# Cross attention's maxima: two pieces of the first two pairs joined by a difference, its positive part and one VectorE instruction a head

## The chip, the cores and the metric

The kernel runs on the 8 cores of one Trainium2 chip, two cores to each of the 4 batches. Each core computes 128 of the 256 rows of its batch and doesn't talk to the others. The metric is device time in microseconds of the slowest core.

## The reference, cut to what matters

One decoder layer, pre-normalized: self attention with a pruned context, cross attention over 1601 context rows, and a mixture of experts.

```python
x = x + self_attention(layernorm(x))
# cross attention: 16 heads of 8 channels, 1601 keys
q, k, v = proj(layernorm(x), Wq, bq), proj(ctx, Wk, bk), proj(ctx, Wv, bv)
scores = einsum('bhqd,bhkd->bhqk', q, k) / sqrt(8)
x = x + (softmax(scores) @ v) @ Wo.T + bo
x = x + mixture_of_experts(layernorm(x))
```

The softmax of cross attention is taken less the largest score of its row. The kernel gets that maximum from a pass of its own over the scores, and this pass is what the change touches.

## The kernel before

**Tiles.** The 16 heads of cross attention go in 8 pairs. `Kx` holds the keys of a pair as bf16 terms on 2 x 64 partitions (a head on each half, `SIDE` = 64 rows), `Qx` the queries of a pair in the same layout. A matmul over 64 rows gives one head's scores; the two halves of the array work side by side.

**The maxima.** Queries lie on the partitions, keys along the free axis. The 1601 keys are cut into 4 pieces of 401 (`PIECE`, neighbours overlap by one key). A *set* is one piece of one pair: two matmuls (`max_set`, L839) into two of the four banks of `p_mx`, and one VectorE reduction over both heads (`take_set`, L1357) into `set_max`. Sets alternate between banks 2, 3 and 0, 1; so TensorE makes set n only when VectorE has taken set n - 2 (`set_taken`). After the fourth set of a pair VectorE joins the four values (L1363, `xmax_joined`), GpSimd writes the maximum in two bf16 terms into `q2_terms` (L525, L527, `xmax_ready`), and TensorE turns the pair's rows once more, with the maxima in them (`max_rows`, L849); ScalarE keeps them as `Qm` (`keep_rows`, L1138).

**The loop.** 8 pairs by 4 steps (`PLAN`): TensorE makes the scores of a step with keys on the partitions (L859), ScalarE takes the exponential (L1154, L1157), TensorE sums values (`sums`, L911). Each step also issues one set, `SETS_AHEAD` = 7 sets ahead of the scores. In the third step of a pair stands `max_rows` of the next pair. The score banks are `p_s0`, `p_s1` and `p_w`; `p_y` holds the sums.

**Ahead of the loop.** ScalarE spreads the terms of the queries into `q2_terms` (`spread`, L1113: the first pair's channels apart, then three instructions for the rest, `q2_spread`). TensorE stacks the queries of pair 0 (L823), VectorE copies them to `Qx` (L1352), and the sets of pair 0 begin. The queries of pairs 1 to 7 are stacked after the third spread (`q2_spread` 5), and ScalarE copies them to `Qx` (`keep_queries`, L1130, `qx_act`). Between the sets TensorE does dummy matmuls of 512 columns (`keep_warm`, L551). All engines run their own instructions in the order written.

Of the kernel before, what the change touches and what calls it, by code (L numbers as in the profile page):

```python
# [18 lines left out]
P = 128  # L19
# [147 lines left out]
def build(nc, x3, ctxT, w_all, cols, row_bias, masks, out):  # L167
    with ExitStack() as ctx:
# [177 lines left out]
        set_made, set_taken = sem("set_made"), sem("set_taken")  # L346
        xmax_joined, xmax_step, xmax_ready = (sem(n) for n in ("xmax_joined", "xmax_step", "xmax_ready"))
# [199 lines left out]
        def _(pe):  # L547
# [280 lines left out]
            def max_set(idx):  # L828

                p, u = divmod(idx, SETS)  # L830
                if idx == 0:
                    pe.wait_ge(qx_dve, 1)
                elif u == 0:
                    pe.wait_ge(qx_act, stack_of(p))
                if idx >= 2:
                    pe.wait_ge(set_taken, idx - 1)
                for s in range(2):
                    rows = slice(s * SIDE, (s + 1) * SIDE)
                    mm = pe.matmul(p_mx[:, 2 - 2 * (idx % 2) + s, 0:PIECE], Qx[rows, p, :],  # L839
                                   Kx[rows, p, PIECE_AT[u]:PIECE_AT[u] + PIECE], start=True, stop=True)  # L840
                mm.then_inc(set_made, 1)
# [49 lines left out]
            def sums(n):  # L891
# [5 lines left out]
                elif part == 2 and n == STEPS * LAST:  # L897
                    pe.wait_ge(set_taken, NP * SETS)
# [38 lines left out]
            max_set(3)  # L937
            pe.wait_ge(vx_kept, len(VGROUPS))
            for idx in range(SETS, SETS_AHEAD - 1):
                keep_warm(p_s0, 2)  # L940
                max_set(idx)
            keep_warm(p_s0, 2)
            max_rows(0)
            max_set(SETS_AHEAD - 1)
            for n in range(len(PLAN)):
# [9 lines left out]
                if n + SETS_AHEAD < NP * SETS:  # L955
                    max_set(n + SETS_AHEAD)
# [244 lines left out]
        def _(dve):  # L1201
# [346 lines left out]
```

## Time and profile before

| | us |
|---|---|
| three runs | 92.66, 93.63, 94.83 (median 93.63) |
| the profiled execution | 93.08 |
| its span on the slowest core (core 7) | 91.3 |
| spans of the other cores | 90.1 to 90.9 |

Some 1.8 us of an execution lie outside the span of instructions. The granted TensorE clock is 1.00 of full speed on seven cores and 0.999 on one. Over the span TensorE is busy 89%, VectorE 74%, ScalarE 57% and GpSimd 25%. All times below are of core 7, counted from the start of its span: the sets of maxima begin at 38.5 us, the loop at 44.0, and the last set is taken at 70.8. In rows of the trace a matmul's own length is longer than the distance to the next one, as they are pipelined; the same holds for VectorE and ScalarE by 0.1 us or so.

### The profile page before, as it was taken

Reading aid. Unit: us, or ns where it says so; the run is one execution under the profiler, and the core shown is the slowest. Engines: PE = TensorE matmul, PEld = TensorE weight load, DVE = VectorE, ACT = ScalarE, POOL = GpSimd, SP = SyncE. Lnnn points to the kernel's source line nnn. Section 1 sums busy time; section 2 is a strip of 40 time slices with the busy share of each in tenths; the row PEclk is TensorE's granted clock in tenths of the full one; section 3 lists DMA queues with packets and bytes.
Section 4 is the critical chain, followed back from the end, with each engine's and each line's share of the span. In section 5 each row is a group of like instructions: output and inputs, shape, how many; then the busy total and the mean of one; then the engine's idle time right before and its main releaser. Section 6 shows DMA issues by size and latency. Waiting matters only on the chain.

```text
span 91.3 us, 2679 instructions; the slowest of 8 cores (90.1 to 91.3 us)
## 1 busy us (share of the span) xinstructions
PE 81.6 (89%) x1073; PEld 49.6 (54%) x1073; DVE 67.3 (74%) x184; ACT 51.9 (57%) x116; POOL 22.7 (25%) x63
## 2 busy tenths in 40 slices
PE   5989599999999999789879999998999899988990
PEld 1315354374464789432336676665667586655470
DVE  5547899959969653599999999999999402267841
ACT  4025119930164224952587999999789959202850
POOL 6348799920000002601251601101010100003000
DMA  1879920568999998000000000000000000000001
GB/s 35 128 179 271 322 83 0 201 175 203 286 206 295 207 179 290 24 0 0 4 0 11 0 7 0 7 0 0 7 0 7 0 0 0 7 0 0 4 0 29
DMA packets 3308, 7.22 MB, mean 79 GB/s; under 512 B 480, under 2 KB 1504, under 8 KB 3296
## 3 DMA queue, kind: packets, MB, share of 16 engines
q1 hardware_dynamic: 2720, 5.82, 24.3%
q10 hardware_dynamic: 576, 1.24, 5.8%
q8 instruction: 8, 0.13, 0.6%
q14 instruction: 4, 0.03, 0.2%
HBM read 5.76 MB, written 1.30 MB: 77 GB/s over the span
## 4 chain that ended last, share of the span: by engine, by line
PE 61%; DVE 21%; ACT 5%; issue 5%; DMA 3%; POOL 2%; DVEq 0%; POOLq 0%
PE p_y L911 13%; DVE set_max L1357 10%; PE p_sc L859 10%; PE p_mx L839 4%; PE p_mx L608 4%; PE p_mx L571 3%; ACT k_part L1052 3%; DMA xin<-in_x 3%; PE p_mx L922 2%; PE p_mx L629 2%; POOL rstd L459 1%; ACT probs L1154 1%; PE p_mx L652 1%; PE p_sc L1014 1%; PE p_sc L849 1%
## 5 line engine op out<-in xcount | busy, mean ns | idle before, releaser
L1357 DVE TENSOR_REDUCE set_max<-p_mx 128x2 f32<-128x802 f32 x32 | 30.2, 987 | 0.9 <-PE p_mx L839 0.5
L1154 ACT ACTIVATE probs<-p_sc 128x512 f32<-128x512 f32 x48 | 26.8, 595 | 3.5 <-PE p_sc L859 2.6
L859 PE MATMUL p_sc<-Qm,Kx 64*128 64x128 bf16 (+1 forms) x208 | 13.9, 219 | 1.1 <-ACT probs L1154 0.9
L911 PE MATMUL p_y<-probs,Vx 128*32 128x128 f32 (+1 forms) x392 | 14.3, 270 | 0.0
L839 PE MATMUL p_mx<-Kx,Qx 64*128 64x401 bf16 x64 | 11.9, 334 | 1.4 <-DVE set_max L1357 0.6
L859 PEld LDWEIGHTS p_sc<-Qm,Kx 64*128 64x128 bf16 (+1 forms) x208 | 8.5, 94 | 7.0 <-ACT probs L1154 3.4
L911 PEld LDWEIGHTS p_y<-probs,Vx 128*32 128x32 f32 (+1 forms) x392 | 9.4, 109 | 2.6 <-ACT probs L1154 0.9
L525 POOL CAST q_terms<-xmax 128x2 bf16<-128x2 f32 x8 | 1.5, 192 | 26.7 <-DVE xmax L1363 26.7
L1052 ACT ACTIVATE k_part<-p_mx,col 128x1024 bf16<-128x1024 f32 (+1 forms) x6 | 5.2, 928 | 3.7 <-PE p_mx L571 3.6
L551 PE MATMUL p_mx<-warm 128*128 128x512 bf16 x14 | 5.7, 553 | 1.0 <-DVE warm L1218 1.0
L1277 DVE CUSTOM_DVE_ANT_0 raw<-p_mx,penalty 128x256 f32<-128x256 f32 x16 | 5.7, 420 | 0.9 <-PE p_mx L608 0.9
L839 PEld LDWEIGHTS p_mx<-Kx,Qx 64*128 64x128 bf16 x64 | 3.7, 96 | 3.4 <-DVE set_max L1357 2.2
L551 PE MATMUL p_sc<-warm 128*128 128x512 bf16 x16 | 4.6, 381 | 0.0
L505 POOL TENSOR_TENSOR rstd<-var,minus_half 128x1 f32<-128x1 f32 x1 | 0.6, 560 | 16.1 <-ACT square L1104 16.1
L1368 DVE COPY yT<-p_y 128x512 f32<-128x512 f32 (+1 forms) x2 | 1.2, 620 | 4.2 <-PE p_y L911 4.2
L608 PE MATMUL p_mx<-k_sb,q_head 32*128 32x256 f32 x32 | 3.9, 398 | 0.2 <-ACT k_part L1052 0.2
L571 PE MATMUL p_mx<-ctx_sb,w 128*128 128x512 f32 (+1 forms) x8 | 3.1, 516 | 0.9 <-issue 0.9
L551 PEld LDWEIGHTS p_mx<-warm 128*128 128x128 bf16 x14 | 1.8, 134 | 3.4 <-issue 2.2
L608 PEld LDWEIGHTS p_mx<-k_sb,q_head 32*128 32x128 f32 x32 | 2.7, 184 | 1.6 <-issue 1.6
L1080 ACT ACTIVATE sminT<-p_mx 16x128 bf16<-16x128 f32 x1 | 0.3, 266 | 5.7 <-PE p_mx L708 5.7
L1138 ACT ACTIVATE Qm<-p_sc 128x128 bf16<-128x128 f32 x8 | 2.2, 274 | 2.1 <-PE p_sc L849 2.1
L542 POOL TENSOR_TENSOR rstd<-var,minus_half 128x1 f32<-128x1 f32 x1 | 0.6, 573 | 10.7 <-DVE var L1407 10.7
(266 smaller groups left out, 157.0 us busy)
## 6 DMA issues: line engine op xcount, KB each, us to landing
scr_k<-k_part SPq DMA_DIRECT2D x3, 400.2 KB, 2.7
Kx<-scr_k ACTq DMA_DIRECT2D x3, 400.2 KB, 8.7
Kx<-scr_k SPq DMA_DIRECT2D x3, 400.2 KB, 10.1
w<-in_w_all SPq DMA_DIRECT2D x1, 960.0 KB, 11.5
ctx_sb<-in_ctxT SPq DMA_DIRECT2D x1, 512.0 KB, 8.2
mask<-in_masks SPq DMA_DIRECT2D x1, 358.0 KB, 6.0
rowb<-in_row_bias SPq DMA_DIRECT2D x1, 324.0 KB, 8.9
ctx_sb<-in_ctxT SPq DMA_DIRECT2D x1, 288.5 KB, 8.5
```

Source lines behind the costliest of these rows:

```text
L551: pe.matmul(bank, warm[:], warm[:].unsqueeze(1).to_broadcast([P, QUAD, P]), start=True, stop=True)
L571: pe.matmul(p_mx[:, i, 0:n], w[:, W_XK:W_XK + C], ctx_sb[:, k0:k0 + n], start=True, stop=True).then_inc(kx_made, 1)
L608: mm = pe.matmul(raw_bank[g][:, s * T:(s + 1) * T], q_head[rows, 2 * half + s, :], k_sb[rows, :], start=True, stop=True)
L629: mm = pe.matmul(vx_bank[n][0:rows, i * C:(i + 1) * C], ctx_sb[:, c * P:c * P + rows], w[:, W_XV:W_XV + C], start=True, stop=True)
L839: mm = pe.matmul(p_mx[:, 2 - 2 * (idx % 2) + s, 0:PIECE], Qx[rows, p, :], Kx[rows, p, PIECE_AT[u]:PIECE_AT[u] + PIECE], start=True, stop=True)
L859: return pe.matmul(sc_bank(unit(n, s))[0:keys, c0:c0 + OWN], Kx[rows, p, c * P:c * P + keys], Qm[rows, p, :], start=True, stop=True)
L911: mm = pe.matmul(y_bank[part][tile0:tile0 + VCOLS, y0 + q0:y0 + q0 + width], Vx[0:rows, v0:v0 + VCOLS], probs[0:rows, (2 * n + s) % PROBS, ...
L1052: nc.scalar.activation(k_part[:, part, k0:k1], p_mx[:].rearrange("p b n -> p (b n)")[:, k0:k1], ACT.Identity, bias=col[:, B_XK:B_XK + 1]). ...
L1138: nc.scalar.activation(Qm[:, p, :], sc_bank(rows_unit(p))[:, 0:OWN], ACT.Copy).then_inc(bank_done, 1)
L1154: nc.scalar.activation(probs[0:rows, e + s, 0:width], sc_bank(unit(n, s))[0:rows, 0:width], ACT.Exp).then_inc(bank_done, 1)
L1277: nc.vector.tensor_tensor_reduce(raw[:, h, :], raw_bank[pair % QUAD][:, s * T:(s + 1) * T], penalty[:], 1.0, HUGE, ALU.add, ALU.min, smin[ ...
L1357: nc.vector.tensor_reduce(set_max[:, p % 2, :, u:u + 1], p_mx[:, 2 - 2 * (idx % 2):4 - 2 * (idx % 2), 0:PIECE], AX.X, ALU.max).then_inc(se ...
```

## The change

For pairs 0 and 1 (`ASIDE` = 2) pieces 0 and 3 are no longer reduced one by one. TensorE makes the scores of piece 0 and, into the same banks, adds the scores of piece 3 with negated queries (`Qneg`): their difference. ScalarE keeps its positive part (`keep_aside`) in SBUF as `aside`. TensorE makes piece 3 as a set of its own, and VectorE adds `aside` to it and takes the maximum, in one two-input instruction a head: s3 + max(s0 - s3, 0) is the larger of the two. `SETS_AHEAD` becomes 8.

```diff
+ASIDE = 2
+TAKEN_SETS = [(p, u) for p in range(NP) for u in range(SETS) if u or p >= ASIDE]
-SETS_AHEAD = SETS + 3
+SETS_AHEAD = SETS + 4
...
@@ TensorE
+            def max_aside(p, banks):
+                max_piece(p, 0, banks)
+                pe.wait_ge(q_negated, p + 1)
+                max_piece(p, SETS - 1, banks, Qneg, False).then_inc(aside_made, 1)
...
-            max_set(0)
-            pe.wait_ge(vx_kept, 3)
-            max_set(1)
-            keep_warm(p_s1, 2)
-            max_set(2)
+            max_set(0, 1)
+            pe.wait_ge(vx_kept, len(VGROUPS))
+            max_set(0, 2)
+            max_aside(0, (p_s0, p_y))
+            max_set(0, 3)
             pe.wait_ge(q2_spread, 5)
             pe.wait_ge(x1_ready, 1)
             stack_queries(1)
             stack_queries(2)
-            max_set(3)
-            pe.wait_ge(vx_kept, len(VGROUPS))
-            for idx in range(SETS, SETS_AHEAD - 1):
+            pe.wait_ge(aside_kept, 2)
+            max_aside(1, (p_w, p_y))
+            for u in range(1, 3):
                 keep_warm(p_s0, 2)
-                max_set(idx)
+                max_set(1, u)
             keep_warm(p_s0, 2)
             max_rows(0)
-            max_set(SETS_AHEAD - 1)
+            max_set(1, 3)
+            pe.wait_ge(aside_kept, 4)
...
@@ ScalarE
+            def keep_aside(p, banks):
+                act.wait_ge(aside_made, p + 1)
+                for s in range(2):
+                    nc.scalar.activation(aside[:, p, s], banks[s][:, 0:PIECE], ACT.Relu).then_inc(aside_kept, 1)
+            def negate_queries(p):
+                nc.scalar.activation(Qneg[:, p], Qx[:, p], ACT.Copy, scale=-1.0).then_inc(q_negated, 1)
...
@@ VectorE, take_set
+                if p < ASIDE and u == SETS - 1:
+                    for s in range(2):
+                        dve.wait_ge(aside_kept, 2 * p + s + 1)
+                        nc.vector.tensor_tensor_reduce(both_pieces[:, s], p_mx[:, b + s, 0:PIECE], aside[:, p, s], 1.0, -HUGE,
+                                                       ALU.add, ALU.max, set_max[:, p % 2, s, u:u + 1]).then_inc(set_taken, 1)
```

How the instructions move, at three places. First TensorE, from the first set up to the rows of pair 0, before (L839 is a set, L823 the stacking, L551 a dummy, L849 the rows):

```order
L839 MATMUL p_mx<-Kx,Qx 128x401 x4
L551 MATMUL p_sc<-warm 128x512 x2
L839 MATMUL p_mx<-Kx,Qx 128x401 x2
L823 MATMUL p_sc<-ident_bf,q_terms 128x128 x7
L839 MATMUL p_mx<-Kx,Qx 128x401 x2
L551 MATMUL p_sc<-warm 128x512 x2
L839 MATMUL p_mx<-Kx,Qx 128x401 x2
L551 MATMUL p_sc<-warm 128x512 x2
L839 MATMUL p_mx<-Kx,Qx 128x401 x2
L551 MATMUL p_sc<-warm 128x512 x2
L849 MATMUL p_sc<-ident_bf,q_terms 128x128
```

The same stretch of TensorE in the change, up to the dummies ahead of the first set of pair 1 (L857 is a piece, L844 the stacking, L572 a dummy):

```order
L857 MATMUL p_mx<-Kx,Qx 128x401 x4
L857 MATMUL p_sc<-Kx,Qx 128x401
L857 MATMUL p_y<-Kx,Qx 128x401
L857 MATMUL p_sc<-Kx,Qneg 128x401
L857 MATMUL p_y<-Kx,Qneg 128x401
L857 MATMUL p_mx<-Kx,Qx 128x401 x2
L844 MATMUL p_sc<-ident_bf,q_terms 128x128 x7
L857 MATMUL p_sc<-Kx,Qx 128x401
L857 MATMUL p_y<-Kx,Qx 128x401
L857 MATMUL p_sc<-Kx,Qneg 128x401
L857 MATMUL p_y<-Kx,Qneg 128x401
L572 MATMUL p_sc<-warm 128x512 x2
```

The matmuls into `p_sc` and `p_y` are the two asides. The second stands ahead of both first sets of pair 1, behind the stacking, and needs the copied and negated queries of pair 1.

Second ScalarE, from the second half of the query spreads up to the first copy of the rows, before:

```order
L1113 ACTIVATE q_terms<-q_part 128x16x2
L1059 ACTIVATE Vx<-p_sc 128x64x8
L1113 ACTIVATE q_terms<-q_part 128x112x3
L1113 ACTIVATE q_terms<-q_part 128x112x2
L1113 ACTIVATE q_terms<-q_part 128x112
L1130 ACTIVATE Qx<-p_sc 128x384
L1130 ACTIVATE Qx<-p_sc 128x512
L1138 ACTIVATE Qm<-p_sc 128x128
```

And in the change (L1146 spreads, L1163 negates, L1160 takes the positive part, L1177 copies the stacked queries):

```order
L1146 ACTIVATE q_terms<-q_part 128x112x3
L1163 ACTIVATE Qneg<-Qx 128x128
L1146 ACTIVATE q_terms<-q_part 128x112x2
L1160 ACTIVATE aside<-p_sc 128x401
L1160 ACTIVATE aside<-p_y 128x401
L1146 ACTIVATE q_terms<-q_part 128x112
L1177 ACTIVATE Qx<-p_sc 128x384
L1163 ACTIVATE Qneg<-Qx 128x128
L1177 ACTIVATE Qx<-p_sc 128x512
L1160 ACTIVATE aside<-p_sc 128x401
L1160 ACTIVATE aside<-p_y 128x401
L1188 ACTIVATE Qm<-p_sc 128x128
```

The third spread, for which the stacking waits, now stands behind the first two positive parts, which wait for TensorE; the copy of the rows stands behind the last two.

Third VectorE, the first two pairs, before:

```order
L1352 CAST Qx<-p_y 128x128
L1357 TENSOR_REDUCE set_max<-p_mx 128x2 x4
L1363 TENSOR_REDUCE xmax<-set_max 128x2
L1357 TENSOR_REDUCE set_max<-p_mx 128x2 x4
L1363 TENSOR_REDUCE xmax<-set_max 128x2
```

And the first pair in the change (L1412 is the two-input instruction and the reading of its result):

```order
L1402 CAST Qx<-p_y 128x128
L1415 TENSOR_REDUCE set_max<-p_mx 128x2 x2
L1412 ISA both_pieces,set_max<-p_mx,aside 128x401
L1412 ISA set_max 128x1
L1412 ISA both_pieces,set_max<-p_mx,aside 128x401
L1412 ISA set_max 128x1
L1421 TENSOR_REDUCE xmax<-set_max 128x2
```

Of four reductions over both heads two are left, and two instructions over one head each stand behind them.

## Rows read from the trace of the kernel before

**Rows 1.** The page's chain of waits, by line, share of the span.

```profile
PE p_y L911 13%; DVE set_max L1357 10%; PE p_sc L859 10%; PE p_mx L839 4%; PE p_mx L608 4%; PE p_mx L571 3%; ACT k_part L1052 3%; DMA xin<-in_x 3%; PE p_mx L922 2%; PE p_mx L629 2%; POOL rstd L459 1%; ACT probs L1154 1%; PE p_mx L652 1%; PE p_sc L1014 1%; PE p_sc L849 1%
```

**Rows 2.** Busy time by stretch, before the loop and in it; first the columns.

```profile
core 7: us, PE busy (x) PEld busy (x) DVE busy (x) ACT busy (x) POOL busy (x), PEclk, DMA share, GB/s
38.40:41.80 3.40, 2.78 (x19) 0.96 (x19) 2.88 (x4) 2.10 (x5) 0.00 (x0) 1.00 0.00 0
50.80:54.80 4.00, 4.00 (x100) 2.69 (x93) 3.81 (x6) 3.73 (x9) 1.47 (x4) 1.00 0.02 4
```

**Rows 3.** Timeline of VectorE: start us, us, instruction [idle before, releaser].

```profile
38.09 0.29 DVE L1352 CAST Qx<-p_y 128x128 bf16<-128x128 f32 x1 [0.41 <-PE p_y L823]
38.91 3.69 DVE L1357 TENSOR_REDUCE set_max<-p_mx 128x2 f32<-128x802 f32 x4 [0.53 <-PE p_mx L839]
42.64 0.16 DVE L1363 TENSOR_REDUCE xmax<-set_max 128x2 f32<-128x8 f32 x1
42.72 3.68 DVE L1357 TENSOR_REDUCE set_max<-p_mx 128x2 f32<-128x802 f32 x4
46.44 0.16 DVE L1363 TENSOR_REDUCE xmax<-set_max 128x2 f32<-128x8 f32 x1
```

**Rows 4.** Timeline of TensorE, 38 to 47.3 us.

```profile
38.53 0.52 PE L839 MATMUL p_mx<-Kx,Qx 64*128 64x401 bf16 x4 [0.47 <-DVE Qx L1352]
...
40.24 0.56 PE L823 MATMUL p_sc<-ident_bf,q_terms 128*128 128x128 bf16 x7
...
41.86 0.35 PE L839 MATMUL p_mx<-Kx,Qx 64*128 64x401 bf16 x2
...
44.00 0.41 PE L859 MATMUL p_sc<-Qm,Kx 64*128 64x128 bf16 x8
44.66 0.34 PE L839 MATMUL p_mx<-Kx,Qx 64*128 64x401 bf16 x2 [0.26 <-DVE set_max L1357]
...
45.48 0.40 PE L859 MATMUL p_sc<-Qm,Kx 64*128 64x128 bf16 x8
...
46.57 0.40 PE L859 MATMUL p_sc<-Qm,Kx 64*128 64x128 bf16 x8 [0.52 <-ACT probs L1154]
...
47.20 0.23 PE L849 MATMUL p_sc<-ident_bf,q_terms 128*128 128x128 bf16 x1
```

**Rows 5.** Timeline of TensorE, in the loop and near its end.

```profile
50.84 0.40 PE L859 MATMUL p_sc<-Qm,Kx 64*128 64x128 bf16 x8
...
54.80 0.40 PE L859 MATMUL p_sc<-Qm,Kx 64*128 64x128 bf16 x8
...
71.11 0.40 PE L859 MATMUL p_sc<-Qm,Kx 64*128 64x128 bf16 x8
71.69 0.22 PE L849 MATMUL p_sc<-ident_bf,q_terms 128*128 128x128 bf16 x1 [0.18 <-POOL q_terms L527]
```

**Rows 6.** Timeline of VectorE in self attention: the two-input instruction (16 of them).

```profile
20.25 0.42 DVE L1277 CUSTOM_DVE_ANT_0 raw<-p_mx,penalty 128x256 f32<-128x256 f32 x1
20.60 0.08 DVE L1277 DVE_READ_ACCUMULATOR2_ANT smin<- 128x1 f32 x1
20.60 0.42 DVE L1277 CUSTOM_DVE_ANT_0 raw<-p_mx,penalty 128x256 f32<-128x256 f32 x1
```

**Rows 7.** Timeline of ScalarE, 38.5 to 46 us.

```profile
38.58 0.38 ACT L1113 ACTIVATE q_terms<-q_part 128x224 bf16<-128x224 bf16 x1
38.84 0.68 ACT L1113 ACTIVATE q_terms<-q_part 128x112 bf16<-128x112 bf16 x1
...
43.67 0.28 ACT L1138 ACTIVATE Qm<-p_sc 128x128 bf16<-128x128 f32 x1 [2.07 <-PE p_sc L849]
44.43 1.09 ACT L1154 ACTIVATE probs<-p_sc 128x512 f32<-128x512 f32 x2 [0.48 <-PE p_sc L859]
```

**Rows 8.** Line 1130 alone: durations in ns min/median/max, first and last start.

```profile
L1130 ACT ACTIVATE Qx<-p_sc x2: 490/541/592, 40.6 to 41.0; 128x384 bf16<-128x384 f32 x1, 128x512 bf16<-128x512 f32 x1
```

**Rows 9.** Timeline of GpSimd: the second of its two steps for pair 0.

```profile
43.14 0.20 POOL L527 TENSOR_TENSOR q_terms<-xmax,q_terms 128x2 bf16<-128x2 f32 x1
```

More of the change, by code:

```diff
@@ L115, with set_at, taken @@
 SETS = 4
-SETS_AHEAD = SETS + 3
+ASIDE = 2
+TAKEN_SETS = [(p, u) for p in range(NP) for u in range(SETS) if u or p >= ASIDE]
+def set_at(p, u):
+    return TAKEN_SETS.index((p, u))
+def taken(at):
+    return at + 1 + sum(p < ASIDE and u == SETS - 1 for p, u in TAKEN_SETS[:at + 1])
+ALL_TAKEN = taken(len(TAKEN_SETS) - 1)
+SETS_AHEAD = SETS + 4
 CENTRE_AFTER = NP * SETS - 1
@@ L226, in build @@
         raw = sb("raw", [P, H, T])
+        both_pieces = sb("both_pieces", [P, 2, PIECE])
+        Qneg = sb("Qneg", [P, ASIDE, OWN], BF16)
         smin = sb("smin", [P, H])
@@ L826, in stack_queries, with max_piece, max_set @@
                 mm.then_inc(qx_made, 1)
-            def max_set(idx):
-                p, u = divmod(idx, SETS)
-                if idx == 0:
+            def max_piece(p, u, banks, queries=Qx, start=True):
+                if p == 0:
                     pe.wait_ge(qx_dve, 1)
-                elif u == 0:
+                else:
                     pe.wait_ge(qx_act, stack_of(p))
-                if idx >= 2:
-                    pe.wait_ge(set_taken, idx - 1)
                 for s in range(2):
                     rows = slice(s * SIDE, (s + 1) * SIDE)
-                    mm = pe.matmul(p_mx[:, 2 - 2 * (idx % 2) + s, 0:PIECE], Qx[rows, p, :],
-                                   Kx[rows, p, PIECE_AT[u]:PIECE_AT[u] + PIECE], start=True, stop=True)
-                mm.then_inc(set_made, 1)
+                    mm = pe.matmul(banks[s][:, 0:PIECE], queries[rows, p, :], Kx[rows, p, PIECE_AT[u]:PIECE_AT[u] + PIECE],
+                                   start=start, stop=True, skip_group_check=True)
+                return mm
+            def max_aside(p, banks):
+                max_piece(p, 0, banks)
+                pe.wait_ge(q_negated, p + 1)
+                max_piece(p, SETS - 1, banks, Qneg, False).then_inc(aside_made, 1)
+            def max_set(p, u):
+                at = set_at(p, u)
+                if at >= 2:
+                    pe.wait_ge(set_taken, taken(at - 2))
+                b = 2 - 2 * (at % 2)
+                max_piece(p, u, (p_mx[:, b], p_mx[:, b + 1])).then_inc(set_made, 1)
             def max_rows(p):
@@ L1122, in _ @@
             keep_values(3)
-            for part in range(3):
+            def keep_aside(p, banks):
[4 more added lines that the diff above has]
+                nc.scalar.activation(Qneg[:, p], Qx[:, p], ACT.Copy, scale=-1.0).then_inc(q_negated, 1)
+            for part in range(3):
+                if part == 1:
+                    act.wait_ge(qx_dve, 1)
+                    negate_queries(0)
+                if part == 2:
+                    keep_aside(0, (p_s0, p_y))
                 act.wait_ge(q2_rest, (1, 3, 4)[part])
@@ L1369, in keep_sums @@
                                       y_bank[part][:, 0:len(pairs) * OWN]).then_inc(yT_kept, 1)
-            for idx in range(NP * SETS):
-                take_set(idx)
+            for p, u in TAKEN_SETS:
+                take_set(p, u)
+                idx = p * SETS + u
                 if idx == KEEP_AFTER:
```

28 lines of the change are left out of this document (18 added, 10 removed).

## The prediction

> **What bounds the kernel now.** I read the chain of waits first [rows 1]. It names two lines of cross attention at its head: the value sums on TensorE (L911, 13%) and the maxima on VectorE (L1357, 10%). The next view tells which of them ends last, and where: busy time by stretch [rows 2]. From 50.8 to 54.8 us TensorE is busy 4.00 of 4.00 us and VectorE 3.81; from 38.4 to 41.8 us TensorE is busy 2.78 of 3.40 and VectorE 2.88. So there are two stages. In the loop TensorE has no room, and VectorE runs just behind it. Ahead of the loop TensorE waits.
>
> The third view is the two engines in order of time. VectorE takes a set of maxima (two heads by 401 keys, 802 numbers) in 0.99 us, and four of them in 3.69: they start 0.90 apart, since (3.69 - 0.99) / 3 = 0.90 [rows 3]. With its join a pair of heads takes 3.80 us of VectorE (from the join at 42.64 to that at 46.44). On TensorE the third scores of one pair and of the next start at 50.84 and 54.80 [rows 5]: 3.96 us a pair, 0.16 more than VectorE needs. So 1 us less of VectorE inside the loop is worth nothing there. It is worth something only where TensorE waits for VectorE, and there are three such places: the set at 44.66 (0.26 us idle before it) and the maxima's rows of pair 1 at 47.20 [rows 4], and the rows of pair 7 at 71.69 (0.18 us) [rows 5]. The rows of a pair need the joined maxima and GpSimd's two small steps, which end 0.70 us after the join starts (42.64 to 43.34) [rows 3, 9].
>
> **What is taken off VectorE.** Pieces 0 and 3 of pairs 0 and 1 leave the plain reduction: four sets at 0.90. In come four two-input instructions of 401 numbers. The nearest row is the same instruction over 256 numbers with a PSUM and an SBUF input: 0.42 us, and the next starts 0.35 after it [rows 6]. The slope to the plain set is (0.90 - 0.35) / (802 - 256) = 1.0 ns a number, so 401 numbers start 0.35 + 0.145 = 0.495 apart. A pair then saves 1.80 - 0.99 = 0.81 us, two pairs 1.62. Bounds: 0 (if a two-input number cost as much as two of the plain set, 0.90) and 1.62.
>
> **What is put on ScalarE and TensorE, and where.** TensorE gets four pairs of matmuls for four taken away, and loses one dummy pair; one pair is 0.17 us of issue (four matmuls in 0.52, of which 0.34 is the last one's own length [rows 4]). That is nearly nothing in sum. ScalarE gets two negations and four positive parts. A copy of 384 and of 512 numbers out of PSUM takes 0.49 and 0.59, and the two start 0.4 apart (40.6 and 41.0) [rows 8]; so 401 numbers come to 0.50, with the next 0.40 behind. A negation of 128 numbers lies between 0.28 (the copy of 128) and 0.38 (224 bf16 numbers) [rows 7]; I take 0.30. Together 4 x 0.40 + 2 x 0.20 = 2.0 us in a stretch where ScalarE waits anyway: nothing in sum too. What counts is the order, as these steps now stand one behind another ahead of the first scores. I walk it in the clock of the trace of before.
>
> ScalarE negates from 38.58 (where its second spread stood [rows 7]) to 38.88. TensorE starts on new weights 0.15 after they are made (38.38 to 38.53 [rows 3, 4]), so the negated piece runs 39.03 to 39.37. The positive parts run 39.41 and 39.81 to 40.31. Only now comes the third spread, the one that took 0.68 [rows 7]: from 40.21 to 40.89. The queries of pairs 1 to 7 can be stacked at 41.03, where they were at 40.24: **0.79 late**. VectorE meanwhile ends pair 0 early: 38.91 + 2 x 0.90, two at 0.495, then the join at 41.83 where it was at 42.64.
>
> But its next set must now wait. The stacked queries are copied by ScalarE 41.41 to 41.90 and negated to 42.25; TensorE does piece 0 at 42.05 and piece 3 with the negated queries at 42.40; two dummies (0.45) follow, and the first set of pair 1 at 43.02, where it was at 41.86. VectorE takes it at 43.40, where it took it at 42.72, after **1.5 us of waiting** (41.91 to 43.40). It takes the two plain sets and the two new instructions of pair 1 and joins at 43.40 + 1.80 + 0.99 + 0.12 = 46.3, where it was at 46.44; the 0.12 is the reading of the result, 0.08, and a short wait [rows 6]. Of the 1.62 us saved 0.15 is left.
>
> TensorE goes on: dummies, second set 43.64, dummies, the rows of pair 0 at 44.26, the copy by ScalarE 0.27 behind it and 0.28 long, the first scores at **44.84** (before 44.00). Part of that is won back, as the set at 44.66 and the dummies behind it had waited. The set of pair 2 waits for VectorE until 45.32, so the second scores start at 46.14 (before 45.48); the third wait for ScalarE, whose exponentials start 0.43 after the scores (44.43 behind 44.00) and take 0.60 [rows 7]: 46.14 + 1.04 + 0.05 = 47.23 (before 46.57). The rows of pair 1 then follow 0.50 behind (a set and its issue), at 47.73, since their maxima have been there since 47.0; before, they waited until 47.20. The loop is **0.53 late**.
>
> **What comes back at the end.** Pairs 0 and 1 have two sets fewer, and the sets are issued eight steps ahead and not seven. So step 24 has no set any more (0.17), and the maxima of pair 7 are there in time: its rows could follow the scores of 71.11 by 0.33, at 71.44 and not 71.69 [rows 5]. That is 0.42 at most. But ScalarE has little room in the loop, 3.73 of 4.00 us [rows 2], and would be the next to be late, so I take 0.30.
>
> **The sum.** 0.53 - 0.30 = +0.23 us: 93.08 (the profiled execution) becomes 93.3. The median of the runs of before is 93.63, 0.55 above that execution, which would make it 93.9. I write 93.6, between them. Bounds of the terms: the late start is between -0.13 (nothing late, and the wait for GpSimd at 47.20 gone) and +0.90 (positive parts at 0.59 and negations at 0.38, each on the path); the end gives back 0 to 0.42. So the profiled execution lies between 92.5 and 94.0.
>
> A rule that speaks against the change: the Trainium skill, "ScalarE: Activation LUTs", section on rules for kernel authors, gives relu to VectorE, not to ScalarE. By the rows of this case four more passes of VectorE over 401 numbers at 0.495 would be 1.98 us, more than the 1.62 saved. By that rule the change would leave VectorE 0.36 us more work, so here the positive part belongs where it is put.
>
> **The rivals.**
> 1. *The late start doesn't come, the gain stays small.* The third spread took 0.68 with 112 numbers, while the one before took 0.38 with 224 [rows 7]; if that was no cost of its own, the stack is 0.30 to 0.40 less late and the end gives 0.42: 93.08 - 0.1 to - 0.5, some 92.8. Against it: nothing in the rows says that it waited for anything.
> 2. *VectorE was the true bound.* Then its whole saving shows: 93.08 - 1.62 = 91.5. For it: VectorE is busy 3.8 of 4.0 us all through the loop. Against it: TensorE shows 4.00 of 4.00, and no wait for VectorE longer than 0.2 us after 45 us. Faster by over 2% only on top of a low run.
> 3. *TensorE falls to 1.2 GHz.* This is the case on the slower side, and its place is 39.4 to 42.6 us. There TensorE now has one set, seven short stacking matmuls and two asides: by my walk some 1.7 us busy of 3.4, where before it was 2.78 of 3.40 at a granted clock of 1.00 [rows 2]. A core whose clock is granted at 1.2 GHz there enters the loop slow, and the loop has no room: a pair of 3.96 us would take up to 7.9. Half a pair to one pair at that level is +2 to +4: 95.3 to 97.3. It decides if one core of eight falls, as the slowest core is the time. For it: the dummies taken out and the waits put in. Against it: no wait of my walk in this stretch is longer than 0.7 us, and none of the waits before it has cost the clock anything. The Trainium skill, "TensorE: Matmul & The Clock Gate", section on the HAM clock gate, says that the throttled level is the default and that activity releases it; the trace shows 1.00 all along and so never the other level.
>
> **How the numbers follow.** The forecast, within 93.0 to 94.2, has 0.58; rival 1 has 0.27; rival 2 has 0.03; rival 3 has 0.12. About 2% (1.9 us) is what a measurement of this kernel can tell from no change, as its runs lie between 92.66 and 94.83. The forecast and rival 1 are both within 2%: 0.85. Slower by over 2% is rival 3: 0.12. Faster is rival 2: 0.03. The range that holds 8 in 10 is 92.5 (rival 1 with a run as low as the lowest) to 95.2 (the late start at its upper bound, from the highest run nearly).
>
> **What would show it.** VectorE idle for 1 to 1.5 us behind the join of pair 0; the new instructions starting 0.5 apart; the stacking at 41.0 and not 40.2; the first scores 0.5 to 0.9 late; a pair in the loop still 3.96 us; no wait before the rows of pair 7. It is wrong if the first set of pair 1 is taken as soon as pair 0 is joined, if pairs in the loop get shorter than 3.9 us, or if a core shows a granted clock under 1.0 after 42 us.

## The result, and the profile after

The changed kernel takes **95.57 us** (median of 4 runs, 95.31 to 97.62); the kernel before, timed beside it, 93.66 us (92.66 to 94.83). The ratio is 1.0234 with an interval of 1.0165 to 1.0304: **slower** than before, though the interval doesn't settle whether by 2% or more; the median lies outside the range of the prediction (92.5 to 95.2). Ratios, here and below, leave out the executions in a second, slower state (cores of a die over 1% longer at a lower granted clock, or the whole over 1.5% above the fastest of its kernel), so they can differ from the quotient of the medians. The profiled execution took 95.69 us, against 93.08 before.

The view by core shows first that the eight cores no longer agree (span from the first to the last instruction, and mean granted TensorE clock):

```profile
core 1: 91.2 us, clock 1.000
...
core 4: 91.3 us, clock 1.000
core 5: 92.7 us, clock 0.982
core 6: 92.1 us, clock 0.981
core 7: 93.9 us, clock 0.964
```

Before, the spans were 90.1 to 91.3 us with no clock under 0.999. So there are two losses: one on the cores that kept the clock, and a second one on those that did not. The page of the slowest core shows where the second lies (span of 93.9 us in 40 slices; each digit of PEclk is the granted clock in tenths):

```profile
PE   5989899999999998569979999999899999987990
...
PEclk9999999999999999965589999999999999999999
```

and the busy time by stretch of the same core, with the columns first:

```profile
core 7: us, PE busy (x) PEld busy (x) DVE busy (x) ACT busy (x) POOL busy (x), PEclk, DMA share, GB/s
38.40:41.80 3.40, 1.72 (x17) 0.73 (x13) 2.90 (x7) 2.65 (x7) 0.32 (x2) 0.85 0.00 0
40.00:42.00 2.00, 1.24 (x11) 0.63 (x11) 1.30 (x6) 1.53 (x4) 0.52 (x3) 0.70 0.00 0
42.00:44.00 2.00, 2.00 (x8) 0.37 (x6) 0.37 (x1) 0.91 (x3) 0.40 (x2) 0.50 0.02 4
44.00:46.00 2.00, 2.00 (x7) 0.39 (x5) 1.57 (x2) 0.00 (x0) 0.00 (x0) 0.50 0.00 0
46.00:48.00 2.00, 1.99 (x15) 0.72 (x14) 1.44 (x7) 1.12 (x3) 0.09 (x1) 0.60 0.00 0
50.80:54.80 4.00, 4.00 (x92) 2.65 (x91) 3.79 (x5) 3.47 (x9) 1.54 (x4) 1.00 0.02 4
```

From 38.4 to 41.8 us TensorE is busy 1.72 of 3.40 us, where it was 2.78 [rows 2]. The granted clock is at 0.50, the 1.2 GHz level, from 40.8 us on and until 47.6: the last row but one has 0.60 on average from 46 to 48. The two kernels' first sets start at different times, 38.53 and 37.88 on core 7; over 3.40 us laid at the same distance from the first set TensorE was busy 2.78 us on every core of before and 1.76 to 1.77 on those cores of after whose clock held.

For the first loss, core 1 is the one to read, as its clock stays at 1.00. All times below are counted from the first set of maxima on TensorE of the same core (38.53 in [rows 4], on core 7; 37.56 here), because this start differs by up to 1 us between cores at full clock. VectorE of core 1, in order of time (start, length, instruction, idle before and releaser), answers to [rows 3]:

```profile
40.86 0.16 DVE L1421 TENSOR_REDUCE xmax<-set_max 128x2 f32<-128x6 f32 x1
42.46 1.90 DVE L1415 TENSOR_REDUCE set_max<-p_mx 128x2 f32<-128x802 f32 x2 [1.45 <-PE p_mx L857]
44.27 0.57 DVE L1412 CUSTOM_DVE_ANT_0 both_pieces<-p_mx,aside 128x401 f32<-128x401 f32 x1
44.76 0.08 DVE L1412 DVE_READ_ACCUMULATOR2_ANT set_max<- 128x1 f32 x1
44.76 0.57 DVE L1412 CUSTOM_DVE_ANT_0 both_pieces<-p_mx,aside 128x401 f32<-128x401 f32 x1
...
45.38 0.16 DVE L1421 TENSOR_REDUCE xmax<-set_max 128x2 f32<-128x6 f32 x1
```

The new instructions start 0.49 apart, and VectorE saves its 0.8 us a pair. Between the two pairs it is idle for 1.45 us. ScalarE and TensorE of core 1 say what it waits for, and answer to [rows 7] and [rows 4]:

```profile
38.45 0.51 ACT L1160 ACTIVATE aside<-p_sc 128x401 f32<-128x401 f32 x1 [0.28 <-PE p_y L857]
38.85 0.50 ACT L1160 ACTIVATE aside<-p_y 128x401 f32<-128x401 f32 x1
39.24 0.70 ACT L1146 ACTIVATE q_terms<-q_part 128x112 bf16<-128x112 bf16 x1
40.38 0.49 ACT L1177 ACTIVATE Qx<-p_sc 128x384 bf16<-128x384 f32 x1 [0.43 <-PE p_sc L844]
```

```profile
37.56 0.52 PE L857 MATMUL p_mx<-Kx,Qx 64*128 64x401 bf16 x4 [0.47 <-DVE Qx L1402]
...
40.00 0.56 PE L844 MATMUL p_sc<-ident_bf,q_terms 128*128 128x128 bf16 x7 [0.66 <-ACT q_terms L1146]
41.01 0.33 PE L857 MATMUL p_sc<-Kx,Qx 64*128 64x401 bf16 x1 [0.45 <-ACT Qx L1177]
...
41.54 0.61 PE L572 MATMUL p_sc<-warm 128*128 128x512 bf16 x2
42.08 0.34 PE L857 MATMUL p_mx<-Kx,Qx 64*128 64x401 bf16 x2
42.35 0.60 PE L572 MATMUL p_sc<-warm 128*128 128x512 bf16 x2
42.89 0.34 PE L857 MATMUL p_mx<-Kx,Qx 64*128 64x401 bf16 x2
...
44.29 0.41 PE L891 MATMUL p_sc<-Qm,Kx 64*128 64x128 bf16 x8 [0.18 <-ACT Qm L1188]
...
47.02 0.22 PE L881 MATMUL p_sc<-ident_bf,q_terms 128*128 128x128 bf16 x1
```

The chain is the one the prediction walked: the third spread stands behind the two positive parts and ends at 39.94, the stacking starts at 40.00 (2.44 behind the first set, before 1.71), then come the copy, the second aside, two dummies, and only then the first set of pair 1. On core 7 the same dummies and sets run at the lower clock:

```profile
42.11 1.03 PE L572 MATMUL p_sc<-warm 128*128 128x512 bf16 x2
43.08 0.52 PE L857 MATMUL p_mx<-Kx,Qx 64*128 64x401 bf16 x2
43.53 1.04 PE L572 MATMUL p_sc<-warm 128*128 128x512 bf16 x2
44.49 0.51 PE L857 MATMUL p_mx<-Kx,Qx 64*128 64x401 bf16 x2
```

Two dummies and a set take 1.41 us (43.08 to 44.49) there, and 0.81 on core 1 (42.08 to 42.89). In us behind the core's own first set, read off such timelines of TensorE:

| | first scores | rows of pair 1 | a pair in the loop | rows of pair 7 | end |
|---|---|---|---|---|---|
| before, core 1 | 5.47 | 8.67 | 3.96 | 33.02 | 52.65 |
| after, core 1 (clock 1.000) | 6.73 | 9.46 | 4.02 | 34.03 | 53.64 |
| after, core 7 (0.964) | 8.66 | 11.83 | 4.02 | 36.42 | 56.02 |

So core 1 lost 0.99 us: 0.79 up to the rows of pair 1, 0.22 from there to the rows of pair 7, and 0.02 came back behind them. Core 7 lost 3.27 (it ended at 52.75 before), of which 2.4 came with the clock, and 1.93 of these (8.66 against 6.73) ahead of the first scores; as its first set came 0.65 us earlier than before (37.88 against 38.53), its span grew by 2.6 (91.3 to 93.9), which is the 2.61 of the profiled execution.

### The profile page after: what moved, and what is told of

The parts are those of the page before. It is cut to its first block, busy times and chain, and to the rows that moved or that the text cites. A ratio compares the mean times of both kernels' runs of the same rounds, so it can differ in the third digit from the quotient of the medians.

```text
span 93.9 us, 2721 instructions; the slowest of 8 cores (91.2 to 93.9 us)
## 1 busy us (share of the span) xinstructions
PE 84.6 (90%) x1075; PEld 50.4 (54%) x1075; DVE 66.2 (70%) x188; ACT 54.3 (58%) x122; POOL 22.7 (24%) x63
## 4 chain that ended last, share of the span: by engine, by line
PE 70%; DVE 10%; ACT 9%; issue 3%; DMA 3%; POOL 1%; DVEq 0%; POOLq 0%
PE p_y L943 13%; PE p_sc L891 12%; PE p_mx L857 6%; PE p_mx L629 4%; PE p_mx L592 3%; ACT probs L1204 3%; PE p_sc L572 3%; ACT k_part L1085 3%; DMA xin<-in_x 3%; PE p_mx L954 2%; PE p_mx L650 2%; POOL rstd L480 1%; PE p_sc L881 1%; PE p_mx L673 1%; PE p_sc L1047 1%
## 5 line engine op out<-in xcount | busy, mean ns | idle before, releaser
L1415 DVE TENSOR_REDUCE set_max<-p_mx 128x2 f32<-128x802 f32 x28 | 26.9, 989 | 4.0 <-PE p_mx L857 3.4
L857 PE MATMUL p_mx<-Kx,Qx 64*128 64x401 bf16 x60 | 11.5, 357 | 1.1 <-DVE set_max L1415 0.6
L572 PE MATMUL p_mx<-warm 128*128 128x512 bf16 x14 | 6.0, 573 | 1.0 <-DVE warm L1268 1.0
L857 PEld LDWEIGHTS p_mx<-Kx,Qx 64*128 64x128 bf16 x60 | 3.5, 98 | 3.7 <-issue 2.8
L572 PE MATMUL p_sc<-warm 128*128 128x512 bf16 x14 | 5.3, 482 | 0.0
L572 PEld LDWEIGHTS p_mx<-warm 128*128 128x128 bf16 x14 | 1.8, 132 | 3.4 <-issue 2.2
```

Source lines behind the costliest of these rows:

```text
L572: pe.matmul(bank, warm[:], warm[:].unsqueeze(1).to_broadcast([P, QUAD, P]), start=True, stop=True)
L857: mm = pe.matmul(banks[s][:, 0:PIECE], queries[rows, p, :], Kx[rows, p, PIECE_AT[u]:PIECE_AT[u] + PIECE], start=start, stop=True, skip_gro ...
L1415: nc.vector.tensor_reduce(set_max[:, p % 2, :, u:u + 1], p_mx[:, b:b + 2, 0:PIECE], AX.X, ALU.max).then_inc(set_taken, 1)
```

## The experiments

The theory from the two traces had three parts, each with its own rival: (a) the late start comes from the order on ScalarE and TensorE; (b) the clock falls because TensorE has too little to do ahead of the loop, and it is that, and not the new instructions, which costs the slowest core; (c) the 0.06 us a pair. For every execution listed below, span and mean granted clock of each core are known. "Low cores" are those with a mean under 0.99, out of all cores of all executions of a kernel; the "even span" is the median span of the cores at 1.00. For the kernel before these are 58 of 368 (46 executions) and 90.3 us, for the changed one **25 of 32** and 91.3.

### Does the thin stretch cost the clock? (e1, e4)

e1 is the changed kernel with eight dummy matmuls where TensorE waits, nothing moved.

```
             max_aside(0, (p_s0, p_y))
+            keep_warm(p_s1, 3)
             max_set(0, 3)
+            keep_warm(p_s1, 3)
...
             pe.wait_ge(aside_kept, 2)
+            keep_warm(p_s0, 2)
             max_aside(1, (p_w, p_y))
```

> The changed kernel with eight dummy matmuls put into the waits of TensorE ahead of the loop: three ahead of the third set and three behind it, two ahead of the second aside. They compute nothing that is used. Theory (the slowest core pays for a clock granted at 1.2 GHz, because TensorE has too little to do between 38 and 42 us): all cores at a granted clock of 1.00, all spans near 91.2 to 91.5 us as on cores 1, 3 and 4 of the changed kernel, first scores some 6.8 us behind the first set on every core, time 93.0 to 94.3, ratio to before 1.00 to 1.01. Rival (the clock falls for another reason, or the late start alone is the loss): clocks of 0.96 to 0.98 stay on some cores, or they go and the time stays at 95.3 or more.

Measured: 94.88 us (93.81 to 95.72), ratio 1.0134 (0.9964 to 1.0303). Low cores 3 of 32; even span 91.3, the same as without them. All cores at 1.00 had been expected, and three of the four executions still had one low core, so the median came down by 0.7 us only, and by time alone e1 can't be told from the changed kernel. The count of low cores can. Busy time of core 7 in the stretches where it had fallen:

```profile
40.00:42.00 2.00, 2.00 (x16) 0.79 (x15) 0.93 (x5) 1.61 (x4) 0.89 (x4) 1.00 0.00 0
42.00:44.00 2.00, 2.00 (x12) 0.61 (x11) 1.55 (x2) 0.69 (x3) 0.04 (x1) 1.00 0.02 4
```

e4 is the mirror of it: the kernel **before**, with its eight dummies ahead of the loop taken out and nothing else.

```
             max_set(1)
-            keep_warm(p_s1, 2)
             max_set(2)
...
-                keep_warm(p_s0, 2)
                 max_set(idx)
-            keep_warm(p_s0, 2)
             max_rows(0)
```

> The kernel before without the eight dummy matmuls that stand between its first seven sets; nothing else is changed. Theory (a thin stream ahead of the loop costs the clock): some cores with a granted clock of 0.96 to 0.98, those cores 1 to 2.4 us longer, time 94.5 to 96 against 93.7, though no step is late. Rival (the clock falls from something else in the change, such as the asides): granted clock 1.00 on all cores and the time of before or 0.1 us less.

Measured: 95.16 us (94.48 to 96.49), ratio 1.0209 (1.0035 to 1.0382), and 32 of 32 cores low, where "some" had been expected. Busy time of its core 7:

```profile
38.40:41.80 3.40, 1.78 (x15) 0.80 (x15) 3.37 (x6) 1.16 (x3) 0.00 (x0) 0.77 0.00 0
41.80:44.00 2.20, 1.91 (x15) 0.72 (x15) 2.20 (x4) 0.48 (x2) 0.92 (x4) 0.50 0.01 4
```

What follows: in a kernel without any of the change's work the clock falls behind a stretch of 1.78 of 3.40 us busy, as it does behind 1.72 in the changed kernel. This loss needs neither the asides nor the negations; the emptier stretch is enough, and filling it takes the falls in this place away. The clock does not fall on every core each time: core 1 of the changed kernel was also busy 1.72 us in that stretch, and kept 1.00. The dummies of e1 cost nothing, as they stand in waits.

A low mean does not say where a clock fell. The traces do, and there are three places. In the changed kernel all five low cores fell between 39.9 and 42 us, in or right behind the thin stretch. The slowest cores of e9 (core 3) and e5 (core 1) fell long before it, at 11 and at 27 us, in work that the change doesn't touch:

```profile
PEclk9999956999999999999999999999999999999999
PEclk9999999999995559999999999999999999999999
```

In all traces, one execution a kernel, with TensorE's busy time in the 3.40 us from 0.13 ahead of the first set (on cores whose clock held there):

| kernels | busy | cores that fell in or right behind this stretch | cores that fell at 11 or 27 us |
|---|---|---|---|
| e4 | 1.70 | 8 of 8 | 0 |
| after | 1.76 to 1.77 | 5 of 8 | 0 |
| e2 (below) | 2.24 to 2.25 | 2 of 8 | 2 |
| the other eleven | 2.74 to 3.27 | 0 of 88 | 13 |

The 13 make the first set late (39.0 to 40.6 us, where 37.4 to 38.6 is usual) and change next to nothing behind it: core 1 of e5, with its first set at 40.61, has its first scores 4.77 behind, as the others. They cost a core 1 to 3 us of span in any version, as much as separates the versions here. Before has no trace of an execution with a low core, so where its 58 fell isn't known.

### Is the order the cause of the late start? (e2, e3, e5)

e2 puts the third spread ahead of the positive parts; e3 is e2 with five dummies.

```
                 if part == 1:
                     act.wait_ge(qx_dve, 1)
                     negate_queries(0)
-                if part == 2:
-                    keep_aside(0, (p_s0, p_y))
                 act.wait_ge(q2_rest, (1, 3, 4)[part])
                 spread(part, PAIR, C)
+            keep_aside(0, (p_s0, p_y))
```

> The changed kernel with one move: ScalarE's third spread of the queries stands ahead of the first two positive parts, so that the stacking no longer waits for them. Theory (the late start comes from the order on ScalarE): the stacking at about 1.7 us behind the first set, as in the kernel before (1.7), not 2.4; the first set of pair 1 about 0.3 to 0.5 us earlier than in the changed kernel, first scores 6.3 us behind the first set where the clock holds. The waits of TensorE get shorter, so fewer cores fall to 1.2 GHz; time 94 to 95. Rival (the chain behind the stacking sets the start: copy, negation, second aside): first scores stay at 6.7 us and the time at 95.3 or more.

> Both of these: the third spread first, three dummies ahead of the third set, two ahead of the second aside. Theory: granted clock 1.00 on all cores, first scores 6.3 us behind the first set on all, time 92.8 to 94.0, ratio to before 0.995 to 1.005: the VectorE time saved is worth nothing, since the loop has no room on TensorE. Rival (VectorE's saving of 1.6 us counts once start and clock are mended): 92.2 or less, ratio 0.985.

Measured: e2 93.91 us (93.70 to 95.33), ratio 1.0144 (1.0002 to 1.0287), low cores 13 of 40, even span 90.5; e3 94.52 (92.97 to 95.40), ratio 1.0046 (0.9875 to 1.0216), 5 of 32, 90.65. On cores at 1.00 the first scores of e2 come 6.00 behind the first set and the rows of pair 1 8.74: 0.73 and 0.72 earlier than after the change (6.73 and 9.46). Of the 0.79 lost up to the rows of pair 1 this one step's place gives back 0.72. The chain came out shorter than expected (6.00 against 6.3). VectorE still waits 0.72 us between the pairs. The five dummies of e3 are not quite free: its first scores come at 6.11. Its hope for a clock of 1.00 on all cores failed, but none of the three low cores in its trace fell in the stretch, while two of e2 did, without the dummies.

e5 is e3 and takes the rest too: the first set of pair 1 goes ahead of its aside, and its second set no longer has dummies ahead of it. The cut is against the changed kernel, so its first line is already in e3.

```
+            keep_warm(p_s0, 2)
+            max_set(1, 1)
             max_aside(1, (p_w, p_y))
-            for u in range(1, 3):
-                keep_warm(p_s0, 2)
-                max_set(1, u)
+            max_set(1, 2)
             keep_warm(p_s0, 2)
             max_rows(0)
```

> The changed kernel put in another order: the third spread ahead of the positive parts, dummies in the waits, and the first set of pair 1 ahead of the second aside, its second set ahead of the dummies. All is still computed. Theory (what VectorE saves is worth something only where the loop starts, and the changed kernel lost it to the second aside standing ahead of the sets of pair 1): VectorE waits under 0.3 us behind the join of pair 0; first scores 4.9 us behind the first set (before 5.5, changed 6.7); cores with a clock of 1.00 at 89.5 us (before 90.3, changed 91.3); ratio to before 0.99. Rival (the chain of copy, negation, aside and rows on ScalarE holds the start anyway): first scores at 5.5 or later, span 90.3 or more.

Measured: 93.51 us (91.86 to 94.40), ratio 0.9895 (0.980 to 0.999), low cores 5 of 48, even span 89.55. VectorE of core 2 at the seam of the pairs:

```profile
40.89 0.16 DVE L1421 TENSOR_REDUCE xmax<-set_max 128x2 f32<-128x6 f32 x1
40.97 1.88 DVE L1415 TENSOR_REDUCE set_max<-p_mx 128x2 f32<-128x802 f32 x2
```

The wait of 1.45 us is gone, and the first scores are at 4.77 instead of 6.73. The same arithmetic that made the kernel slower makes it 1% faster in this order (the interval just stays under 1; the even spans, 89.55 against 90.3, say it more clearly).

### What is the saving worth, and how far ahead should the sets be? (e6, e7, e8)

e8 is the order of e5 without piece 0 of pairs 0 and 1: it is neither computed nor taken, so no positive parts, no negations, three plain sets for each of these pairs. It stands for the saving at no price.

> Piece 0 of pairs 0 and 1 is left out of the maxima and nothing stands in for it: no aside, no negation, no positive part; the maxima are over three pieces. So VectorE has two sets less (1.8 us) at no cost elsewhere; dummies as in the kernel before. It is the most that this idea can bring. Theory (the saving counts up to the start of the loop, then TensorE has no room): rows of pair 0 at 3.9 us behind the first set (before 4.9), first scores at 4.5, cores with a clock of 1.00 at 89.3 to 89.6 us. Rival (VectorE bounds the loop): 88.5 us. Second rival (no gain at all, TensorE or ScalarE bounds the start too): 90.2 us.

Measured: 93.37 us (91.70 to 94.64), ratio 0.9943 (0.9858 to 1.0028); even span 89.5, as e5's 89.55. So e5 already has what there is in this order: 0.8 us of span for 1.6 us of VectorE work. (Its first scores came at 4.85, its rows of pair 1 at 7.71, those of e5 at 7.80.) With other distances and waits, e6 and e9 below go under it.

e6 is e5 with the sets issued seven steps ahead, as before the change; e7 is e1 with seven.

```
-SETS_AHEAD = SETS + 4
+SETS_AHEAD = SETS + 3
...
-            max_set(1, 3)
             pe.wait_ge(aside_kept, 4)
```

> The same with the sets issued seven steps ahead of the scores, as in the kernel before, and not eight. Theory (with eight the set of a pair's first step follows 0.5 us behind the one of its last step and waits, 0.07 us a pair in pairs 2 to 4): pairs of 3.96 us in the loop as before, where the changed kernel has 4.02; 0.2 us less than the kernel with eight. The rows of pair 7 may wait again, 0.1 us. Rival (the 0.07 us come from something else than how far ahead the sets run): pairs stay at 4.02.

> The changed kernel with the eight dummies and only the distance of the sets put back to seven. Against the run with the dummies alone, whose cores with a clock of 1.00 have 91.3 us. Theory: pairs of 3.96 us and 91.1 us. Rival (the distance doesn't matter): pairs of 4.02 and 91.3.

Measured: e6 93.82 us (91.34 to 94.24, 12 runs), ratio **0.9819** (0.9728 to 0.9911), even span 89.3; the rows of pair 1 at 7.51 instead of 7.80. e7: 96.04 (95.76 to 96.50), ratio 1.0272 (1.0192 to 1.0353), low cores 8 of 40, even span 91.5. So e7 is slower than the changed kernel itself, with fewer low cores: each of its five executions had one or two, and the two in its trace fell at 27 us. I expected seven to bring the pairs back from 4.02 to 3.96 us. In both kernels they stayed at 4.02. So the distance alone is not what makes the pairs longer.

### What makes a pair 0.06 us longer? (e9 to e12)

The other candidate is in the diff: `max_piece` waits for the stacked queries ahead of **every** set, where before only the first set of a pair did. These waits are met already in the loop. e9 is e6 and e11 is e5 with one such wait a pair again; e10 is the kernel before with a wait ahead of every set.

```
-                else:
+                elif p and u == (1 if p < ASIDE else 0):
                     pe.wait_ge(qx_act, stack_of(p))
```

> The kernel with the early set and the sets seven steps ahead, with one thing taken out: the change made TensorE wait for the copied queries of the pair ahead of every set, where the kernel before waited once a pair; here it waits once a pair again. The waits taken out are for something that has long happened. Theory (a second wait in front of a set costs TensorE 0.07 us in the step where sets follow close, once a pair): pairs of 3.96 us in the loop where the same kernel with the waits has 4.02; cores with a clock of 1.00 at 89.0 us against 89.3; ratio to before 0.98. Rival (satisfied waits cost nothing, the 0.07 us lie in the order of banks or in VectorE): pairs stay at 4.02, 89.3 us.

> The kernel before with that one thing put in: the wait for the copied queries of the pair stands ahead of every set, and nothing else of the change. Theory of the second wait: pairs of 4.02 us in the loop instead of 3.96, so 0.2 to 0.3 us more on cores with a clock of 1.00 (90.5 to 90.6 against 90.3). Rival: 3.96 and 90.3.

> The kernel with the early set and the sets eight steps ahead, waiting once a pair. It tells seven from eight with the waits out of the way. Theory: pairs of 3.96 us, cores with a clock of 1.00 at 89.3 us (89.55 with the waits), so seven steps ahead stays 0.2 to 0.3 better, since with eight one more set stands between the first scores and the rows of pair 1. Rival (the distance is what lengthens the pairs): 4.02 and 89.55.

Measured: e9 92.76 us (91.16 to 95.17), ratio **0.9859** (0.975 to 0.9968), pairs 3.96, even span 89.1. e10 94.44 us (93.91 to 95.91), ratio 1.0153 (1.0038 to 1.0267), pairs 4.02, even span 90.7 against 90.3. So the waits alone cost the old kernel 0.4 us. (Its ratio says more than that; six of its 32 cores were low, and the spans are the better measure of this edit.) But e11, 93.65 us (91.71 to 94.12), kept pairs of 4.02 with one wait a pair, even span 89.5: the number of waits isn't it either.

What e11 has and e9 has not is where this one wait stands. Seven steps ahead, the first set of a pair is issued in step 1 of a pair, behind whole scores. Eight ahead, it is issued in step 0, from pair 2 on between the two halves of a pair's first scores. e12 keeps the eight of e11 and moves the wait to step 2.

```
-                elif p and u == (1 if p < ASIDE else 0):
+                elif p == 1 and u == 1 or p == 2 and u == 0:
                     pe.wait_ge(qx_act, stack_of(p))
+                elif 1 < p < NP - 1 and u == 2:
+                    pe.wait_ge(qx_act, stack_of(p + 1))
```

> The kernel of e11 (eight sets ahead, one wait for the stacked queries a pair, early sets of pair 1), with this one wait moved from the pair's first set, which is issued between the two halves of a pair's first scores (step 0), to the third set of the pair before (step 2, behind whole scores). It tells apart what costs a pair 0.06 us. Theory A, the place of the wait: a wait among the first scores holds the weight loads behind it back by 0.07 us, and nowhere else does it cost anything. Then the distances between the rows of pairs 2 to 5 are 3.96 us (as with seven ahead and one wait), and not 4.02; cores with a granted clock of 1.00 have a span of 89.3 to 89.4 against 89.5. Theory B, the distance of eight itself: they stay at 4.02 to 4.03, and the span at 89.5. Theory C, the number of waits: e11 would have been at 3.96 already, which it was not.

Measured: pairs of 3.96 on all eight cores; 92.74 us (91.39 and 94.10, two runs), even span 89.4. Weight loads (PEld) of core 1, e11; the first two lines are still of the last step of the pair before, the first half of the first scores starts at 54.48:

```profile
54.18 0.10 PEld L891 LDWEIGHTS p_sc<-Qm,Kx 64*65 64x65 bf16 x1 [0.20 <-ACT Qm L1188]
54.18 0.12 PEld L857 LDWEIGHTS p_mx<-Kx,Qx 64*128 64x128 bf16 x2
54.48 0.31 PEld L891 LDWEIGHTS p_sc<-Qm,Kx 64*65 64x65 bf16 x5 [0.18 <-PE p_sc L891]
54.71 0.13 PEld L857 LDWEIGHTS p_mx<-Kx,Qx 64*128 64x128 bf16 x2
...
55.20 0.38 PEld L943 LDWEIGHTS p_y<-probs,Vx 128*32 128x32 f32 x16
```

and e12, where the first half starts at 54.31, in the part left out:

```profile
54.02 0.10 PEld L893 LDWEIGHTS p_sc<-Qm,Kx 64*65 64x65 bf16 x1 [0.20 <-ACT Qm L1190]
...
54.48 0.09 PEld L859 LDWEIGHTS p_mx<-Kx,Qx 64*128 64x128 bf16 x1
...
54.97 0.38 PEld L945 LDWEIGHTS p_y<-probs,Vx 128*32 128x32 f32 x16
```

The load of the set that belongs to this step comes 0.53 us behind the first one (54.18 to 54.71) with the wait and 0.46 (54.02 to 54.48) without it; the value sums follow 1.02 and 0.95 behind. It is 0.07 us once a pair, wherever the wait for the stacked queries stands in step 0. It is a second wait there: in every kernel each set also waits for its bank (`set_taken`), and step 0 of before, e4, e9 and e12 has that one alone. The ten kernels with both (after, e1 to e3, e5 to e8, e10, e11) have pairs of 4.02 or a little more; these four have 3.96. In steps 1 to 3 the second wait adds nothing that shows: e5 and e6, with it ahead of every set, have the pairs of e11, with it in step 0 alone. Rows of pairs 4 and 5 in the changed kernel, core 1, are 4.02 apart, where [rows 5] has 3.96 between the third scores of two pairs:

```profile
59.18 0.23 PE L881 MATMUL p_sc<-ident_bf,q_terms 128*128 128x128 bf16 x1
...
63.20 0.23 PE L881 MATMUL p_sc<-ident_bf,q_terms 128*128 128x128 bf16 x1
```

## Why the prediction was wrong

Its likeliest case was +0.23 us; seen was +0.99 on a core that kept its clock, and +2.6 in the time. Step by step, in us behind the first set of the core, forecast and core 1 of after:

| step | forecast | seen |
|---|---|---|
| third spread starts, its length | 1.68, 0.68 | 1.68, 0.70 |
| stacking | 2.50 | 2.44 |
| join of pair 0 | 3.30 | 3.30 |
| first set of pair 1; VectorE's wait for it | 4.49; 1.5 | 4.52; 1.45 |
| join of pair 1 | 7.77 | 7.82 |
| second set of pair 1 | 5.11 | 5.33 |
| rows of pair 0 | 5.73 | 6.05 |
| first scores | 6.31 | 6.73 |
| rows of pair 1 | 9.20 | 9.46 |

- **VectorE's part held.** "401 numbers start 0.495 apart" was seen as 0.49, and "of the 1.62 us saved 0.15 is left" as 0.09 (7.91 to 7.82).
- **The late start had the right mechanism and too small a size**: "The loop is 0.53 late", seen 0.79. The mis-sized term is what stands behind the first set of pair 1. The forecast let the next set follow 0.62 later (0.17 for a set, 0.45 for two dummies), and the rows 0.62 after that. Seen was 0.81 (42.08 to 42.89: 0.27 from the set to the dummies, 0.54 from them to the next set) and 0.72; and the first scores came 0.68 behind the rows of pair 0, not 0.58. Together the first scores were 0.42 later than forecast, of which 0.16 came back up to the rows of pair 1, as no set waits for VectorE there any more. The 0.81 stood in the trace of before (core 7), which the forecast priced by four sets in a row instead:

```profile
41.86 0.35 PE L839 MATMUL p_mx<-Kx,Qx 64*128 64x401 bf16 x2
42.13 0.60 PE L551 MATMUL p_sc<-warm 128*128 128x512 bf16 x2
42.67 0.34 PE L839 MATMUL p_mx<-Kx,Qx 64*128 64x401 bf16 x2
```

  The 0.79 was inside the bound of 0.90 given for this term. e2 and e5 show the cause by taking it away. "TensorE gets four pairs of matmuls for four taken away" is two short: piece 3 of pairs 0 and 1 is made twice, once negated. The walk had them in their places, so the sum doesn't change by it.
- **"What comes back at the end" was wrong.** "The maxima of pair 7 are there in time" was true, but the rows are still idle for 0.18 us, now behind ScalarE, where [rows 5] named GpSimd. Timeline of TensorE of core 1:

```profile
71.01 0.40 PE L891 MATMUL p_sc<-Qm,Kx 64*128 64x128 bf16 x8
71.59 0.22 PE L881 MATMUL p_sc<-ident_bf,q_terms 128*128 128x128 bf16 x1 [0.18 <-ACT probs L1204]
```

  The last two pairs became 0.10 us shorter together (4.54 + 3.94 to 4.48 + 3.90), not 0.30. The prediction named ScalarE as the next to be late, and took 0.30 all the same.
- **"A pair in the loop still 3.96 us" was wrong**, by 0.06 us a pair. The step that failed was to price only what the instructions do: the wait that `max_piece` puts ahead of each set was in the diff and in the order, and got no price. Together with the end term this makes +0.22 up to the rows of pair 7, where -0.30 was forecast. (On core 1 one of the pairs took 4.13; before, four of the eight cores also have one of 4.14; that stays unexplained.)
- **Rival 3 happened, with a chance of 0.12 given to it.** This is the step that made the miss: the slowest core lost 2.4 us by it. Its place (39.4 to 42.6 us) and its busy time ("some 1.7 us busy of 3.4", seen 1.72) were right, and its price nearly (95.3 to 97.3; the runs are 95.31 to 97.62). That the price fits is in part luck, as its mechanism was half wrong. It was counted as half a pair to one pair of the loop at the lower clock; in fact 1.93 of the 2.4 us were lost ahead of the first scores, where sets and dummies of 0.81 took 1.41, and the clock was back at 47.6 us, before the rows of pair 1. The sizing of the chance failed: the argument against it was that no single wait was longer than 0.7 us. No single wait was, 0.66 was the longest. But the stretch before the fall was half empty, e1 and e4 show that filling or emptying it decides, and the slowest of eight cores is the time. Before, the clock was not safe either, which one trace at 1.00 could not show: 58 of 368 cores were low, and only 11 of 46 executions had none. Those took 92.2 to 93.1 us; most of the others, and so the median of 93.66, hold one or more fallen cores. The Trainium skill, "TensorE: Matmul & The Clock Gate", part on what is actually happening, says that the throttled state is the default and activity releases it; the trace agrees for this stretch, with 0.50 granted on core 7 behind the thin stretch, and 1.00 again after TensorE was busy all the time from 42 us on. It does not agree at 27 us: there core 1 of e5 was busy 3.87 of the 4.00 us from 24 to 28, like the seven that kept 1.00, and its clock fell all the same.
- **Rival 2 is refuted**: taking 1.8 us off VectorE at no cost (e8) gave 0.8 us of span. The saving is worth something up to the rows of pair 1, and nothing in the loop.

For the whole: late start +0.79 (0.72 of it the third spread's place, by e2), the wait among the first scores and the end +0.20, together the 0.99 us of core 1; then +2.38 on the slowest core with the clock (56.02 - 53.64), -0.65 from its earlier first set (which nobody forecast), and -0.10 as core 7 was that much behind core 1 before (52.75 against 52.65). That makes +2.62, where 2.61 was measured. What stays open is why one core falls and another with the same busy time doesn't, and what makes the clock fall at 11 and 27 us in kernels with and without the change.

The best version is e9: the arithmetic of the change in the order of e5, sets seven steps ahead, one wait a pair. It takes 92.76 us against 94.62 beside it, with a ratio of 0.9859 (0.975 to 0.9968); e6, which differs from it by the waits alone, has 0.9819 with an overlapping interval, so times alone don't separate the two, and even spans do (89.1 and 89.3).

## What to carry to other kernels

Work moved to an idle engine is free only if the first step that somebody waits for does not stand behind it: read what each engine issues next, and put the step with a waiter first. Where a change thins the stream of TensorE ahead of a bound stage, ask what holds the clock there, and take as the chance of a fall that at least one of the eight cores falls, since the slowest is the time. When counting cores with a low clock, look in the trace where each fell. Price a wait by where it stands in TensorE's stream, even when it is always met.

## What the runs showed of the hardware

- The granted clock can fall on some cores of a launch and not on others with the same stream: busy 1.72 of 3.40 us gave a clock of 1.00 on core 1 and 0.50 on core 7 soon after. In e4, the kernel before without its dummies, all 32 cores were low (1.78 busy on core 7). In the traces of the eleven kernels with 2.74 to 3.27 us busy there, none of 88 cores fell behind this stretch, and 13 fell elsewhere, at 11 or 27 us.
- A second wait ahead of a set, already met, costs TensorE 0.07 us between the halves of the first scores, and nothing measurable in the other steps of a pair. The Trainium skill, "TensorE: Matmul & The Clock Gate", part on what each phase is for, says that TensorE pulls weight loads ahead of running matmuls; that such a wait holds a load back fits the later load in e11 (0.53 against 0.46), and no run here shows TensorE's queue itself.
- ScalarE's third spread is slow by itself: its 112 numbers took 0.68 us before and 0.70 behind the positive parts, while a positive part of 401 numbers takes 0.51. So its 0.68 was a cost of its own, against rival 1.
